# A three-stage layer kernel: x loaded ahead of the weight casts, tile 0's stores on another queue, the down product waiting chunk by chunk, y by blocks in PSUM bank pairs

**Trace summary.** How to read it: one execution, slowest core, us unless ns; L and a number is a source line. 1 busy time by engine, 2 the same in 40 slices (tenths; PEclk the granted TensorE clock), 3 DMA queues, 4 the chain that set the end, 5 groups by cost and what they waited for, 6 DMA issues and landing times.

```text
span 2470.0 us, 28034 instructions; the slowest of 8 cores (2436.3 to 2470.0 us)
## 1 busy us (share of the span) xinstructions
PE 2051.8 (83%) x9586; PEld 918.8 (37%) x9586; DVE 1546.9 (63%) x2248; ACT 661.9 (27%) x914; POOL 124.7 (5%) x231
## 2 busy tenths in 40 slices
PE   1469999999897987989788768888887888888789
PEld 0134444434443443434333324333333333334344
DVE  2535665566678687785432588667677766757661
ACT  2021221203121131221304641523425152342500
POOL 2300000000001010010000000000000000000000
PEclk9589998889999999999899989999999999999999
DMA  9941644436354453543135001102020100101011
GB/s 194 173 131 45 194 154 145 145 127 206 104 186 154 149 184 120 194 156 120 35 90 175 1 1 43 60 27 76 4 99 1 70 34 35 68 9 60 1 52 68
DMA packets 78812, 240.14 MB, mean 97 GB/s; under 512 B 9040, under 2 KB 18640, under 8 KB 78672
## 3 DMA queue, kind: packets, MB, share of 16 engines
q1 hardware_dynamic: 52000, 162.12, 20.8%
q0 software_dynamic: 26672, 76.23, 10.6%
HBM read 197.09 MB, written 58.72 MB: 104 GB/s over the span
## 4 chain that ended last, share of the span: by engine, by line
PE 41%; DVE 30%; issue 11%; DMA 8%; ACT 8%; DVEq 1%; SPq 0%; ACTq 0%; POOL 0%; POOLq 0%
PE psP L411 11%; PE psP L471 8%; PE psP L389 7%; PE psP L395 7%; PE psP L454 5%; ACT HR L1032 4%; DVE S L815 4%; DMA w3sb<-w3p 4%; DVE YQ L866 3%; DVE BN L524 3%; DVE MN L812 2%; DVE Q L676 2%; DVE TMP L673 2%; DVE MX L811 1%; PE psT L299 1%
## 5 line engine op out<-in xcount | busy, mean ns | idle before, releaser
L454 PE MATMUL psP<-xqT,f1q 128*128 128x512 f16 x2048 | 466.7, 387 | 102.5 <-ACT HR L1032 102.5
L471 PE MATMUL psP<-f2q,HR 128*128 128x512 fp8e4 x2048 | 470.1, 390 | 9.2 <-DVE HR L869 9.2
L389 PE MATMUL psP<-zT,w1sb 128*128 128x512 bf16 (+1 forms) x1408 | 359.7, 402 | 57.1 <-DVE GV L698 55.4
L411 PE MATMUL psP<-w2sb,GV 128*128 128x512 bf16 (+1 forms) x1408 | 337.0, 395 | 32.6 <-DVE GV L698 31.9
L395 PE MATMUL psP<-zT,w3sb 128*128 128x512 bf16 (+1 forms) x1408 | 346.6, 391 | 0.0
L454 PEld LDWEIGHTS psP<-xqT,f1q 128*128 128x128 fp8e4 x2048 | 199.7, 99 | 368.5 <-issue 149.0
L471 PEld LDWEIGHTS psP<-f2q,HR 128*128 128x128 f16 x2048 | 204.2, 101 | 259.2 <-issue 39.7
L1013 ACT ACTIVATE GV<-psP 128x512 bf16<-128x512 f32 (+1 forms) x176 | 104.8, 596 | 522.4 <-PE psP L389 522.1
L389 PEld LDWEIGHTS psP<-zT,w1sb 128*128 128x128 bf16 (+1 forms) x1408 | 139.3, 102 | 237.0 <-issue 117.3
L698 DVE TENSOR_TENSOR GV<-GV,psP 128x512 bf16<-128x512 bf16 (+1 forms) x176 | 120.2, 683 | 171.0 <-PE psP L395 129.0
L411 PEld LDWEIGHTS psP<-w2sb,GV 128*128 128x128 bf16 (+1 forms) x1408 | 136.6, 101 | 215.3 <-issue 92.0
(11 more groups left out here) (108 smaller groups left out, 1499.5 us busy)
## 6 DMA issues: line engine op xcount, KB each, us to landing
XB<-x SPq DMA_DIRECT2D x64, 512.0 KB, 6.9
WB<-f1p SPq DMA_DIRECT2D x64, 512.0 KB, 4.0
WB<-f2T SPq DMA_DIRECT2D x64, 512.0 KB, 4.0
xbh<-XB POOLq DMA_DIRECT2D x32, 512.0 KB, 3.0
XB<-xbh SPq DMA_DIRECT2D x32, 512.0 KB, 5.0
x1h<-XB POOLq DMA_DIRECT2D x32, 512.0 KB, 4.1
XB<-x1h SPq DMA_DIRECT2D x32, 512.0 KB, 4.9
WB<-x1h SPq DMA_DIRECT2D x32, 512.0 KB, 3.4
```

The lines of the kernel that those rows point to most:

```text
L389: mm = e.matmul(psG[fs % 2][0:fsz, :], w1sb[:, o + c * fsz:o + (c + 1) * fsz], zT[:, c, :], start=(c == 0), stop=(c == NC - 1))
L411: mm = e.matmul(pair1[k][hf][:], GV[0:FSZ[fs], fs, k * 128:(k + 1) * 128], w2sb[0:FSZ[fs], fs, hf * 512:(hf + 1) * 512], start=(fs == 0), ...
L454: mm = e.matmul(psH[fc % 2][:], f1q[:, fc, c * 128:(c + 1) * 128], xqT[t % 2][:, c, :], start=(c == 0), stop=(c == NC - 1))
L471: mm = e.matmul(pair2[k % 2][hf][:], HR[:, hslot(t, fc), k * 128:(k + 1) * 128], f2q[:, fc, hf * 512:(hf + 1) * 512], start=(fc == 0), sto ...
```

**Starting point.**

| | us |
|---|---|
| time, median of three | 2453.2 (2447.6 to 2564.99) |
| profiled execution, its own time | 2471.53 |
| span of the profile, slowest of 8 cores | 2470.0 (spans from 2436.3) |
| TensorE busy with matmuls | 2051.8 (83%) |
| VectorE busy | 1546.9 (63%) |
| ScalarE busy | 661.9 (27%) |
| mean granted TensorE clock of the cores | 0.941 to 0.961 |

**Computes.**

```python
def attn(x, log_lambda, B_w, C_w, D_skip, nw, fw, w1, w2, w3):      # x: LayerNorm of the input
    u = rmsnorm(x) * nw
    hs = scan(h = sigmoid(log_lambda) * h + u @ B_w.T)              # 256 states, along the 4096 rows
    x = x + hs @ C_w.T + D_skip * u                                 # y
    z = rmsnorm(x) * fw
    return x + (silu(z @ w1.T) * (z @ w3.T)) @ w2.T                 # first FFN, 2736 wide
def ffn(x, w1, b1, w2, b2):                                         # x: LayerNorm
    h = gelu(act_quant(rmsnorm(x)) @ ternary(w1).T + b1)            # second FFN, 4096 wide
    return act_quant(rmsnorm(h)) @ ternary(w2).T + b2
x = x + attn(layernorm(x), ...)
x = x + ffn(layernorm(x), ...)
```

**Patch.** At the start the four x blocks are loaded first, the rows of B_w go through the weight buffers WB instead of XB, and GpSimd's casts begin after both have landed. Tile 0's four stores go out on SyncE's queue, with semaphores of their own. The six single PSUM banks become three pairs. y is made a block at a time (1024 columns in a pair) instead of half a block at a time in psY; its scaling by the skip weights is a step of its own ahead of it, and the sum is one operation on 1024 columns. The first block of the down product waits for each gated chunk as it uses it, not for all 22, and for the y additions that use the same banks. The blocks of the second FFN's weights are spread over 16 chunk hooks and 6 hooks in the down product, where they stood at all 22 chunk hooks. The pairs also let VectorE add an output block of the down product in one operation, in both FFNs.

```diff
+    s_snw = sem("snw_loaded")
+    s_bwr = sem("bw_rows_loaded")
...
+    s_xs0 = [sem("xb%d_of_tile0_stored" % k) for k in range(NB)]
...
-    psP = [psA("psP%d" % j, [128, TT], F32) for j in range(6)]
+    pairs = [psA("psPair%d" % j, [128, 2 * TT], F32) for j in range(3)]
+    psP = [pairs[j // 2][:, (j % 2) * TT:(j % 2 + 1) * TT] for j in range(6)]
...
+    pairY = (pairs[2], pairs[2], pairs[1], pairs[1])
...
-    pair1 = ((psP[4], psP[5]), (psP[0], psP[1]), (psP[4], psP[5]), (psP[2], psP[3]))
-    pair2 = ((psP[4], psP[5]), (psP[2], psP[3]))
+    pair1 = (pairs[2], pairs[0], pairs[2], pairs[1])
+    pair2 = (pairs[2], pairs[1])
...
+    NHK = NF1 + 16
+    w_hooks = [0, 1, 2, 3, 4, 5, 6, 7, 8, 10, 11, 12, 13, 14, 19, 21] + [NF1 + w for w in (0, 2, 9, 11, 14, 15)]
...
         def bu_half(i, hf):
...
-            if hf == 0 and i > 0:
-                e.wait_ge(s_ya, 2 * NB * i)
-            if hf == 1:
-                e.wait_ge(s_hs, 2 * i + 1)
+            if 2 * i + hf > 0:
+                e.wait_ge(s_hs, 2 * i + hf)
...
-        def y_half(i, k, hf):
-            e.wait_ge(s_hs, 2 * i + 2)
-            n = 2 * (NB * i + k) + hf
-            if k > 0 or hf > 0:
-                e.wait_ge(s_ya, n)
-            for st in range(2):
-                mm = e.matmul(psY[:], HS[k // 2][:, st, (k % 2) * 128:(k % 2 + 1) * 128],
-                              cwsb[:, st, hf * 512:(hf + 1) * 512], start=(st == 0), stop=(st == 1))
+        def y_block(i, k):
+            e.wait_ge(s_hs, 2 * i + k // 2 + 1)
+            if k % 2 == 1:
+                e.wait_ge(s_ya, NB * i + k)
+            elif k == 0 and i > 1:
+                e.wait_ge(s_e, NB * (i - 2) + 3)
+            elif k == 2 and i > 0:
+                e.wait_ge(s_gv, NF1 * i)
+            for hf in range(2):
+                for st in range(2):
+                    mm = e.matmul(pairY[k][:, hf * TT:(hf + 1) * TT],
+                                  HS[k // 2][:, st, (k % 2) * 128:(k % 2 + 1) * 128],
+                                  cwsb[:, st, hf * 512:(hf + 1) * 512], start=(st == 0), stop=(st == 1))
...
-            elif fs in (17, 18, 19, 20):
-                y_half(i, (fs - 17) // 2, (fs - 17) % 2)
+            elif fs in (17, 19):
+                y_block(i, (fs - 17) // 2)
         def s1_block_hook(i, w):
...
-            if w in (5, 6, 7, 8):
-                y_half(i, 2 + (w - 5) // 2, (w - 5) % 2)
+            if w in (4, 6):
+                y_block(i, w // 2)
...
         def ffn_quarter(i, k, q):
...
             if q == 0:
-                e.wait_ge(s_gv, NF1 * (i + 1))
...
+                if k == 0 and i < LAST:
+                    e.wait_ge(s_ya, NB * (i + 1) + 2)
...
+                if k == 3 and i < LAST:
+                    e.wait_ge(s_ya, NB * (i + 1) + 4)
             for fs in range(lo, hi):
+                if k == 0:
+                    e.wait_ge(s_gv, NF1 * i + fs + 1)
...
                 for hf in range(2):
-                    mm = e.matmul(pair1[k][hf][:], GV[0:FSZ[fs], fs, k * 128:(k + 1) * 128],
+                    mm = e.matmul(pair1[k][:, hf * TT:(hf + 1) * TT], GV[0:FSZ[fs], fs, k * 128:(k + 1) * 128],
...
-                if i == NT // 2 - 1 and w == 1:
-                    e.wait_ge(s_wacc, 1)
-                    e.matmul(psY[:, 0:2], ONESF[:], WCOL[:], start=True, stop=True).then_inc(s_wtot, 1)
+            if i == NT // 2 - 1:
+                e.wait_ge(s_wacc, 1)
+                e.wait_ge(s_hs, 2 * (i + 2))
+                e.matmul(psY[:, 0:2], ONESF[:], WCOL[:], start=True, stop=True).then_inc(s_wtot, 1)
...
-        def y_add(i, k, hf):
-            cols = slice(hf * 512, hf * 512 + 512)
-            if hf == 0:
-                v.wait_ge(s_xn, NB * i + k + 1)
-            if tern["blocks"] > 0:
-                v.wait_ge(s_q8, tern["blocks"])
-            cv.inc(v.tensor_scalar(out=TMP[:], in0=dsnB[:, cols], scalar1=AR[:, k:k + 1], scalar2=1.0,
-                                   op0=ALU.mult, op1=ALU.add))
-            cv.wait()
-            cv.inc(v.tensor_tensor(out=XN[k % 2][:, cols], in0=XN[k % 2][:, cols], in1=TMP[:], op=ALU.mult))
-            cv.wait()
-            v.wait_ge(s_y, 2 * (NB * i + k) + hf + 1)
-            v.tensor_tensor(out=XN[k % 2][:, cols], in0=XN[k % 2][:, cols], in1=psY[:],
-                            op=ALU.add).then_inc(s_ya, 1)
-        def z_stats(i, k):
-            v.wait_ge(s_ya, 2 * (NB * i + k + 1))
+        def skip_scale(i, k):
+            v.wait_ge(s_xn, NB * i + k + 1)
+            for hf in range(2):
+                cols = slice(hf * 512, hf * 512 + 512)
+                if tern["blocks"] > 0 and hf == 0:
+                    v.wait_ge(s_q8, tern["blocks"])
+                cv.inc(v.tensor_scalar(out=TMP[:], in0=dsnB[:, cols], scalar1=AR[:, k:k + 1], scalar2=1.0,
+                                       op0=ALU.mult, op1=ALU.add))
+                cv.wait()
+                cv.inc(v.tensor_tensor(out=XN[k % 2][:, cols], in0=XN[k % 2][:, cols], in1=TMP[:],
+                                       op=ALU.mult))
+                cv.wait()
+        def y_add(i, k):
+            v.wait_ge(s_y, NB * i + k + 1)
+            v.tensor_tensor(out=XN[k % 2][:], in0=XN[k % 2][:], in1=pairY[k][:], op=ALU.add).then_inc(s_ya, 1)
+            v.wait_ge(s_ya, NB * i + k + 1)
...
-            elif fs in (17, 18, 19, 20):
-                y_add(i, (fs - 17) // 2, (fs - 17) % 2)
-                if fs in (18, 20):
-                    z_stats(i, (fs - 17) // 2)
+            elif fs in (16, 17):
+                skip_scale(i, fs - 16)
+            elif fs in (18, 20):
+                y_add(i, (fs - 18) // 2)
         def s1_block_hook(i, w):
...
-            if w in (5, 6, 7, 8):
-                y_add(i, 2 + (w - 5) // 2, (w - 5) % 2)
-                if w in (6, 8):
-                    z_stats(i, 2 + (w - 5) // 2)
+            if w in (3, 4):
+                skip_scale(i, w - 1)
+            if w in (5, 7):
+                y_add(i, (w - 1) // 2)
...
-                if i == NT // 2 - 1 and w == 2:
-                    thresholds()
+                for p, n in w_items(i, NF1 + w):
+                    weight_block(p, n)
...
+            if i == NT // 2 - 1:
+                thresholds()
...
+        for k in range(NB):
+            p.wait_ge(s_xl[k], nP(0))
+        p.wait_ge(s_bwr, 32)
...
-        for k in range(NB):
-            store_xb(0, k)
...
         def load_p(i, k):
             if i == 1:
-                s.wait_ge(s_xs[k], nYs(0))
+                s.wait_ge(s_xs0[k], 16)
...
-        s.dma_start(out=XB[0][:].rearrange("p (c n) -> p c n", c=4),
-                    in_=chunks(bwd)[:, 0:4, :]).then_inc(s_xl[0], 16)
-        s.dma_start(out=XB[1][:].rearrange("p (c n) -> p c n", c=4),
-                    in_=chunks(bwd)[:, 4:8, :]).then_inc(s_xl[1], 16)
-        s.dma_start(out=SNW[:], in_=snwd[:]).then_inc(s_small, 16)
+        for k in range(NB):
+            load_p(0, k)
+        s.dma_start(out=SNW[:], in_=snwd[:]).then_inc(s_snw, 16)
+        for j in range(2):
+            s.dma_start(out=WB[j][:].rearrange("p (c n) -> p c n", c=4),
+                        in_=chunks(bwd)[:, 4 * j:4 * j + 4, :]).then_inc(s_bwr, 16)
...
-        for k in (2, 3, 0, 1):
-            if k < 2:
-                s.wait_ge(s_bw, 4 * (k + 1))
-            load_p(0, k)
...
+        for k in range(NB):
+            s.wait_ge(s_xr, k + 1)
+            s.dma_start(out=xbh[blk(0, k), :], in_=XB[k][:]).then_inc(s_xs0[k], 16)
```

More of the change, by code:

```diff
@@ L236, in build @@
     s2.close()
-    psP = [psA("psP%d" % j, [128, TT], F32) for j in range(6)]
+    pairs = [psA("psPair%d" % j, [128, 2 * TT], F32) for j in range(3)]
+    psP = [pairs[j // 2][:, (j % 2) * TT:(j % 2 + 1) * TT] for j in range(6)]
     psT = psA("psT", [128, NC, 128], FP16)
     psY = psA("psY", [128, TT], F32)
+    pairY = (pairs[2], pairs[2], pairs[1], pairs[1])
     psG, psV = (psP[0], psP[2]), (psP[1], psP[3])
-    pair1 = ((psP[4], psP[5]), (psP[0], psP[1]), (psP[4], psP[5]), (psP[2], psP[3]))
-    pair2 = ((psP[4], psP[5]), (psP[2], psP[3]))
+    pair1 = (pairs[2], pairs[0], pairs[2], pairs[1])
+    pair2 = (pairs[2], pairs[1])
     psH = (psP[0], psP[1])
[L251 to L258, removed]
+    nP = lambda i: 16 * (1 if i == 0 else 3 * i)
+    nY = lambda i: 16 * (2 if i == 0 else 3 * i + 1)
+    nE = lambda i: 16 * (3 * i + 5)
+    nL = lambda u: 16 * (3 * (NT - 1) + (3 + u if u < 2 else 4 + u))
+    nYs = lambda i: 16 * (2 * i - 1)
+    nEs = lambda i: 16 * (2 * i + 2 if i < NT - 1 else 2 * i + 1)
     cast_n = {"c": 0}
@@ L271, in build, with w_items @@
     tiles2 = list(range(NT // 2, NT - 1))
[L272 to L284, removed]
+    NHK = NF1 + 16
+    w_hooks = [0, 1, 2, 3, 4, 5, 6, 7, 8, 10, 11, 12, 13, 14, 19, 21] + [NF1 + w for w in (0, 2, 9, 11, 14, 15)]
+    per1 = -(-NWQ // (len(w_hooks) * len(tiles1)))
+    per2 = -(-NWQ // (len(w_hooks) * len(tiles2)))
+    def w_items(i, hook):
```

(80 more changed lines are left out.)

**Estimate beforehand.** Matmuls set the pace, so time is lost where TensorE stands still: 37 us at the start plus 60 us in tiles 1 to 7 make 97, less 22 coming back, so 2453 - 75 = 2378 us, range 2335 to 2420.

**Effect.** Change in run time: -4.5%.

The kernel after takes 2339.76 us (median of four, 2335.61 to 2344.26): ratio to before 0.9549, interval [0.9511, 0.9587], which is about 110 us less; it lies below the forecast 2378 us, near the lower end of the range 2335 to 2420 us. The ratio leaves out executions in which one die ran slower than the other, so it is not the quotient of the plain medians.

The account below looks back on a forecast made before the run.

Parts of the forecast that it names:

- The forecast was 37 us: Start: TensorE's idle time before the first gated product and the stall after three chunks shrink, 37 us in all.
- 16 before the first gated product: Start: x loaded first and a chain shortened through paired y bring the first gated product 16 us sooner.
- 21 for the stall after three chunks: Tile 0: TensorE's 21.05 us stall, tile 1's x waiting for tile 0's stores, goes with the stores' own queue.
- not 36: Start: with x first and the broadcast row the last thing VectorE needs, the first transpose was expected near 36 us.
- The 4 us expected of paired y: Start: the chain from first transpose to first gated product, mostly VectorE's, shrinks by some 4 us.
- That delaying the casts costs nothing: Start: casts begin some 15 us later, yet each chunk finds its weights; TensorE reaches the last chunks 80 us after the first.
- The forecast was 60 us: Tiles 1 to 7: of 94 us of TensorE waits for gated products, y adds and down product, 60 us go.
- 28 us for the down product waiting chunk by chunk: Tiles 1 to 7: the 28.2 us TensorE waits before the down product nearly vanish.
- 23 us for y: Tiles 1 to 7: y adds in pairs, skip scaling moved ahead, leave about 8 of the 31.5 us wait.
- 11 us for the spread: Tiles 1 to 7: spread weight blocks take perhaps a third off the 34.4 us wait for the gated products' VectorE.
- The 22 us for the clock and for VectorE's backlog: Given back from the gain: denser TensorE may run slower and VectorE may fall behind, 22 us for both.
- The backlog half: Down product: VectorE, with six weight blocks of each tile there, may fall behind; part of the 22 us for both.

**Why the prediction was right, and where it was off.**

**The main cause.** The forecast was 2378 us, range 2335 to 2420 us; the kernel took 2340 us. It became 4.5% faster (2453 to 2340 us; ratio 0.9549) because TensorE stands still less in two places: the start, and the gated chunks of the ternary tiles (4 to 6), where VectorE had been the later engine. The new start put into the old kernel by itself shortens the way to tile 1 by 42 us. The second FFN's weight blocks, VectorE's extra work in these tiles, spread in the old kernel by themselves so that six hooks' share falls into the down product, shorten tiles 4 to 6 by 33 us of 466, and undoing the spread in the new kernel costs 35 us (2374.6 against 2339.8 us). The chunk-by-chunk wait of the down product gives another 16 us, in tiles 0 to 3.

**The start: right, mis-sized.** The forecast was 37 us (16 before the first gated product, 21 for the stall after three chunks). With the new start alone in the old kernel they measured 20.3 and 21.6 us, and no later tile gives them back. The first transpose came at 29.5 us, not 36, because the broadcast row too came sooner (in use at 20.4 us, 27.3 before). The 4 us expected of paired y in the chain from there to the first gated product were only 1.6 us: that chain took 109.8 - 47.8 us before and 89.9 - 29.5 us after.

**That delaying the casts costs nothing: true only beside the stores' own queue.** With tile 0's stores back behind the casts the kernel took 2387.4 us; TensorE stood 44 us after three chunks, more than the whole start gains. The own queue and the early x belong together.

**Tiles 1 to 7: the sum right, its split wrong, so the sum is partly luck.** The forecast was 60 us; tiles 1 to 6 gave 61 us and tile 0's down product another 5. But the step failed that gave each part of the change the wait which bears its name: 28 us for the down product waiting chunk by chunk, 23 us for y, 11 us for the spread. What a part is worth hangs on what else is in. Over tiles 1 to 6, added in the order start, spread, paired y, chunk-wise wait, the last three were worth 31, some 19 (a difference of two runs) and 11 us. In the other order, paired y first after the start made these tiles 10 us longer (2415.3 us for the whole kernel), the chunk-wise wait then took 40 us out of them and the spread 29. In a ternary tile of the kernel before VectorE was busy 92 of the 112 us of the gated chunks (TensorE 87) and 26 of the 45 us of the down product, and TensorE met the same late engine wherever it next needed it: at a gated product, a y sum or the down product. With start and paired y in, tiles 4 to 6 took 470 us with neither of the other two, 447 with the chunk-wise wait, 420 with the spread, 421 with both: beside the spread the chunk-wise wait gives these tiles nothing, for in tile 4 of one core the 3.3 us saved there come back as 4.8 us of waits, mostly for z and y. Why paired y gains nothing until the spread is there was seen in waits only: in tile 4 of one core y's shrank from 8.4 to 4.2 us, while those for the gated products and before the down product grew from 15.8 to 18.7 us together.

**The 22 us for the clock and for VectorE's backlog: wrong, the step that misplaced the time.** The forecast let a denser TensorE run at a lower clock, and VectorE fall behind where six weight blocks of each tile now stand in the down product. The clock was read from one stretch with 146.5 of 152 us busy at a granted clock of 0.85 of full speed, on one core. The same tile on six other cores of the same execution took 134 to 136 us, against 152 us, with no less work, so density alone does not explain it; in the new kernel a tile busy 125.8 of 128.8 us ran at 1.00, and the mean clock of the cores went from 0.941 to 0.961 before to 0.959 to 0.966 after. TensorE's busy time fell by some 20 us on cores without such a stretch, in place of growing. That fits what a wait costs beyond itself (44 matmuls took 12.16 us after a wait of 6.51 us and 9.76 us without one), but no run shows that this is all of the 20 us. The backlog half was not nothing: with the six weight blocks in them the down products of tiles 4 to 6 took 151 us in place of 135, while their chunks fell from 331 to 269 us. These 16 us already stand inside the 61 us above and did not come off the sum again; how much of them is VectorE's backlog, and how much TensorE starting the down product without its wait, is not told apart.

Of the 35 us between the 75 forecast and the 110 measured, 22 are this term, which did not come off, 5 the start, 6 the tiles; the small rest is not told apart.

**What to carry to other kernels.**

When one engine meets a late one at several points, the waits by name are not the worth of the changes by name: ask in which phase the late engine has too much work, price moving that work first, and price the other parts beside it. Read a clock that looks like an effect of density on all cores before it enters a sum. When a chain is made to start earlier, follow what else it needs: here the early x would have gained nothing without a queue for the stores that the next x waits for.

**What the runs showed of the hardware.**

**A wait costs more than itself.** The first 44 matmuls of the down product of tile 4, in the kernel before (core 0) and after (core 4). First the timeline of TensorE (start, us, work, idle time ahead in brackets), then the same stretch (length, then busy us and instructions of TensorE, its weight loads, VectorE, ScalarE and GpSimd, granted clock, DMA share, GB/s):

```profile
779.52 12.16 PE L411 MATMUL psP<-w2sb,GV 128*128 128x512 bf16 x44 [6.51 <-DVE GV L698]
779.50:791.70 12.20, 12.18 (x46) 4.78 (x47) 3.64 (x7) 2.37 (x2) 1.86 (x3) 0.80 0.61 193
```

```profile
693.52 9.76 PE L427 MATMUL psPair<-w2sb,GV 128*128 128x512 bf16 x44 [0.17 <-issue]
693.50:703.30 9.80, 9.76 (x44) 4.14 (x44) 8.55 (x17) 1.49 (x2) 1.08 (x2) 1.00 0.48 158
```

After 6.51 us of standing the same work took 2.4 us longer, at a mean granted clock of 0.80 in place of 1.00. In the start of the new kernel, where TensorE mostly stands, the granted clock was 0.50 (60 to 80 us), the lower level of 1.2 GHz, and 1.00, that is 2.4 GHz, from 100 to 170 us, after TensorE had been busy since 90 us.

**A lower clock on two cores of one die.** In the kernel before, from 407 to 535 us, core 0 (first) and core 6 (second), with the same columns:

```profile
407.00:535.00 128.00, 121.64 (x615) 56.89 (x613) 88.91 (x138) 28.71 (x38) 3.73 (x7) 0.99 0.48 164
```

```profile
407.00:535.00 128.00, 123.20 (x525) 54.04 (x525) 75.59 (x116) 30.59 (x39) 2.13 (x4) 0.82 0.41 136
```

Cores 6 and 7 ran at 0.82, cores 4 and 5 of their die at 0.99 and 0.97; the 18 us that it cost them set the slowest core's time. In the profiled execution of the kernel after with the down product waiting for all 22 chunks it was cores 0 and 1 (0.81 from 350 to 450 us, the other six 0.98 to 1.00). The Trainium skill, "TensorE: Matmul & The Clock Gate", Part 1, tells of a current limiter at 13/16 of the clock that takes a whole die once three of its cores run dense matmuls. The 0.81 and 0.82 are near that figure, and in another execution of that same kernel all four cores of a die show a mean clock of 0.82. But in these two traces two cores of four had it, for a stretch only, while all eight ran the same dense work; the measurement decides, and the cause stays open.

**Stores beside a full cast queue.** Issues of tile 0's x blocks, median from issue to landing in the first 130 us, before (software queue) and after (SyncE's):

```profile
xbh<-XB POOLq DMA_DIRECT2D x4, 512.0 KB, 15.2
```

```profile
xbh<-XB SPq DMA_DIRECT2D x4, 512.0 KB, 8.5
```

The DMA engines are full in both (a DMA share of 1.07 before and 1.05 after, from 20 to 130 us), and yet a store that does not stand behind casts lands in about half the time. The Trainium skill, "DMA: Bandwidth & Descriptors", Queues, rings and completion order, says that each DMA engine takes turns between the queues that have work for it; these rows fit that, though they do not show the turns themselves.
